# Cross attention scores on a tile's own partitions, two tiles in turns, in two pieces of keys

### What does this kernel compute?

```python
# x: [16, 112, 256], context: [16, 375, 256], 16 heads of 16 features
x = _layernorm(x + self_attention(x))
Q = split_heads(x @ Wq.T + bq)
K = split_heads(context @ Wk.T + bk)
V = split_heads(context @ Wv.T + bv)
scores = einsum('bhsd,bhnd->bhsn', Q, K) / 4
topk_scores, topk_indices = top_k(scores, 32)
sparse_weights = softmax(topk_scores)
context_out = einsum('bhsk,bhskd->bhsd', sparse_weights, take(V, topk_indices))
x = _layernorm(x + context_out @ Wo.T + bo)
x = _layernorm(x + experts(x))
```

### What was edited?

The scores of a tile are computed by a matmul over only those partitions that hold its heads: 32 where they lie in one group of 32, 64 where they lie in one half, else all 128 (`rows_of`). The tiles are taken in a new order, `TILE_ORDER`, so that the two tiles of a pair read different partitions (0-31 with 32-63, 64-95 with 96-127, 0-63 with 64-127); only the pair of tiles 3 and 10 reads all 128 in both. Each tile's keys come in two pieces, 188 and 187, and the pieces of the two tiles alternate: tile 0 piece 0, tile 1 piece 0, tile 0 piece 1, tile 1 piece 1. ScalarE's copy into `pT` goes to the place of the tile in the new order; all else is as it was.

```diff
--- before.py
+++ after.py
@@ -36,11 +36,22 @@
 G0_USES = ["qk", "sc0", "sc2", "pt0", "pt2", "pv", "aoT", "k0", "q", "v01"]
 G1_USES = ["v", "sc1", "sc3", "pt1", "pt3", "ao", "proj", "k1", "x1T", "v2"]
 G2_USES = ["coT", "x2T", "up0", "up2", "up4", "up6"]
+KSPLIT = 188
+TILE_ORDER = [0, 2, 4, 6, 1, 5, 3, 10, 8, 12, 7, 9, 11, 13]
 Z_USES = ["pv", "co", "wo", "r1", "up1", "up3", "up5", "up7"]
 Y_USES = ["logits", "wT", "wbcA", "wbcB", "y"]
 
 
 FIRST = 3
+
+
+def rows_of(t):
+
+    first, last = P * (t % (len(TILE_ORDER) // DC)), P * (t % (len(TILE_ORDER) // DC)) + P - 1
+    lo, hi = HD * (first // T), HD * (last // T) + HD
+    for size in (QUAD, 2 * QUAD, P):
+        if lo // size == (hi - 1) // size:
+            return slice(size * (lo // size), size * (lo // size) + size)
 
 
 class Seq:
@@ -427,7 +438,8 @@
             def probs_out(seq, s, j):
                 t = 2 * s + j
                 act.wait_ge(t_filled, seq.at(TILES, t + 1))
-                copy(pT[:, :, P * t:P * t + P],
+                first = P * TILE_ORDER[t]
+                copy(pT[:, :, first:first + P],
                      t_ps[0:KC, 0:KCH * P].rearrange("p (c r) -> p c r", c=KCH)).then_inc(t_drained, 1)
 
             def self_exp(A, g):
@@ -802,11 +814,15 @@
             def scores(seq, s):
                 for j in range(2):
                     wait(pe, s_drained[j], seq.at(PAIRS, s))
-                for j in range(2):
-                    t = 2 * s + j
-                    c = t // TPC
-                    lhs = qd[seq.par][:, c, :, :].rearrange("p h t -> p (h t)")[:, P * (t % TPC):P * (t % TPC) + P]
-                    mm(s_ps[j][:, 0:NK], [(lhs, kT[seq.par][:, c, :])]).then_inc(s_filled[j], 1)
+                for part in range(2):
+                    keys_ = slice(KSPLIT * part, min(NK, KSPLIT * part + KSPLIT))
+                    for j in range(2):
+                        t = TILE_ORDER[2 * s + j]
+                        c, rows = t // TPC, rows_of(t)
+                        lhs = qd[seq.par][rows, c, :, :].rearrange("p h t -> p (h t)")[:, P * (t % TPC):P * (t % TPC) + P]
+                        ins = nc.tensor.matmul(s_ps[j][:, keys_], lhs, kT[seq.par][rows, c, keys_], start=True, stop=True)
+                        if part == 1:
+                            ins.then_inc(s_filled[j], 1)
 
             def probs(seq, s, j):
                 pe.wait_ge(p_ready, seq.at(TILES, 2 * s + j + 1))
```

### Where does the old version spend its time?

How to read it: one execution, slowest core, us unless ns; L and a number is a source line. 1 busy time by engine, 2 the same in 40 slices (tenths; PEclk the granted TensorE clock), 3 DMA queues, 4 the chain that set the end, 5 groups by cost and what they waited for, 6 DMA issues and landing times.

```text
span 1247.5 us, 26896 instructions
## 1 busy us (share of the span) xinstructions
PE 1141.2 (91%) x8452; PEld 952.8 (76%) x8452; DVE 1032.5 (83%) x3175; ACT 804.2 (64%) x1982; POOL 461.4 (37%) x710
## 2 busy tenths in 40 slices
PE   3758699999998999989998999989998999999797
PEld 2446588888887888878887888878887888877685
DVE  0299999999997999979998799979998799999410
ACT  1244577686867677666766767666767668685542
POOL 2022225344342525235342524334252433534133
PEclk8878899999999999999998999989999999999798
DMA  3042000000101010010101000010101001000000
GB/s 107 24 195 103 5 25 6 8 26 5 29 4 30 2 29 5 9 27 5 29 2 31 4 22 11 6 30 1 32 2 30 5 6 28 5 6 5 1 5 4
DMA packets 23712, 28.33 MB, mean 23 GB/s; under 512 B 14488, under 2 KB 20352, under 8 KB 23296
## 3 DMA queue, kind: packets, MB, share of 16 engines
q1 hardware_dynamic: 22240, 16.63, 5.1%
q10 hardware_dynamic: 1312, 9.73, 1.9%
HBM read 20.83 MB, written 1.84 MB: 18 GB/s over the span
## 4 chain that ended last, share of the span: by engine, by line
PE 60%; DVE 16%; ACT 11%; issue 9%; POOL 2%; SPq 1%; DMA 1%; DVEq 0%; POOLq 0%; ACTq 0%
PE y_ps L829 17%; PE g L763 12%; PE s_ps L763 7%; PE z_ps L763 6%; DVE topn L645 6%; DVE left L653 6%; PE z_ps L841 5%; PE t_ps L815 5%; ACT hid L460 2%; PE g L799 2%; ACT L579 2%; ACT L576 2%; ACT e_all L424 1%; PE g L841 1%; DVE ln_st L683 1%
## 5 line engine op out<-in xcount | busy, mean ns | idle before, releaser
L653 DVE MATCH_REPLACE8 left<-topn,left 128x375 f32<-128x375 f32 x672 | 353.3, 533 | 0.0
L645 DVE MAX8 topn<-left 128x8 f32<-128x375 f32 x672 | 344.4, 540 | 3.8
L328 POOL TENSOR_TENSOR e_all<-e_all,e_left 128x375 f32<-128x375 f32 x224 | 216.5, 988 | 126.1 <-ACT e_left L416 126.1
L829 PE MATMUL y_ps<-ew_s,hid 128*112 128x256 f32 x1024 | 240.3, 385 | 0.0
L399 ACT ACTIVATE pT<-t_ps 125x384 f32<-125x384 f32 x224 | 112.7, 503 | 160.4 <-PE t_ps L815 158.9
L829 PEld LDWEIGHTS y_ps<-ew_s,hid 128*112 128x112 f32 x1024 | 177.0, 179 | 39.6 <-issue 5.2
L639 DVE MAX8 top<-s_ps 128x8 f32<-128x375 f32 x224 | 117.3, 549 | 67.7 <-PE s_ps L763 63.1
L763 PE MATMUL s_ps<-kT,qd 128*128 128x375 f32 x448 | 166.1, 494 | 3.8 <-DMA qd<-attT 3.8
L321 POOL TENSOR_TENSOR nmax<-top,minus_one 128x2 f32<-128x2 f32 x112 | 21.4, 191 | 400.4 <-DVE top L639 400.0
L347 POOL TENSOR_TENSOR hid<-hid,gate_bc 128x448 f32<-128x448 f32 x128 | 141.2, 1135 | 28.6 <-ACT gate_bc L399 28.6
L815 PEld LDWEIGHTS t_ps<-ident,e_all 128*125 128x125 f32 x672 | 102.4, 193 | 49.7 <-issue 31.1
(11 more groups left out here) (128 smaller groups left out, 1556.1 us busy)
## 6 DMA issues: line engine op xcount, KB each, us to landing
ew_s<-in_ew ACTq DMA_DIRECT2D x2, 4096.0 KB
ctxT_s<-in_ctxT SPq DMA_DIRECT2D x16, 375.0 KB, 3.6
qd_self<-qk_s SPq DMA_DIRECT2D x128, 14.0 KB, 1.8
qd<-attT SPq DMA_DIRECT2D x128, 14.0 KB, 1.8
x<-in_x SPq DMA_DIRECT2D x16, 112.0 KB, 2.1
x0T<-in_xT SPq DMA_DIRECT2D x16, 112.0 KB, 2.1
out_x<-xo SPq DMA_DIRECT2D x16, 112.0 KB, 1.9
wqkv_s<-in_wqkv SPq DMA_DIRECT2D x1, 768.0 KB, 4.9
```

The lines of the kernel that those rows point to most:

```text
L328: nc.gpsimd.tensor_tensor(e_all[p][:, j, :], e_all[p][:, j, :], e_left[:, j, :], ALU.subtract)\
L645: found[j] = step(nc.vector.max(topn[:, j, :], left[p][:, j, :]))
L653: ins = nc.vector.match_replace(left[p][:, j, :], topn[:, j, :], left[p][:, j, :], LOWEST)
L829: last = nc.tensor.matmul(y_ps[0:T, 0:D], hid[:, e, c, :], ew2_s[:, e, c, :], start=False, stop=(e == NE - 1 and c == HC - 1))
```

### How fast was the old version?

| | before |
|---|---|
| time, median of 3 (lowest, highest) | 1251.7 us (1251.04, 1258.05) |
| span of the profiled execution | 1247.5 us |
| TensorE matmul busy | 1141.2 us (91%) |
| TensorE weight load busy | 952.8 us (76%) |
| VectorE busy | 1032.5 us (83%) |
| ScalarE busy | 804.2 us (64%) |
| GpSimd busy | 461.4 us (37%) |
| mean granted TensorE clock | 0.959 |
| score matmuls (L763, `s_ps`) | 448, 166.1 us busy |
| VectorE idle before the first max of a pair (L639) | 67.7 us, 63.1 of it until a score matmul |

### Faster or slower?

Faster: a run takes 1.5% less time than it did.

| | before | after |
|---|---|---|
| time, median (lowest, highest) | 1251.72 us (1251.04, 1258.05) | 1231.65 us (1226.25, 1238.85) |
| ratio, 95% interval | | 0.9846 (0.98 to 0.9891) |
| span of the profiled execution | 1247.5 us | 1237.0 us |
| TensorE matmul busy | 1141.2 us | 1117.7 us |
| score matmuls | 448, 166.1 us busy | 896, 112.7 us busy |

The ratio stands for 19 us (1251.7 x 0.0154), with its interval 14 to 25.

The account below looks back on a forecast made before the run. TensorE was taken to bound the steady part (busy 145.65 of 150 us), VectorE close behind. 96 pairs x 0.5 us made 48 us of TensorE time; 70% counted, 34 us off, gave 1218 us, range 1198 to 1252.

Parts of the forecast that it names:

- the overlap that it rested on: Score matmuls on TensorE: two tiles reading different partitions run side by side, a pair taking four slots of 0.16 us.
- the saving per pair: Score matmuls: 0.38 to 0.62 us, say 0.5, saved in six of seven pairs; tiles 3 and 10 gain nothing.
- The analogy: 32 matmuls of 112 columns writing different output partitions take 0.90 us, 28 ns each instead of 110; row strips may behave so.
- eight pieces in series: Score matmuls of a pair: eight pieces of 188 columns, about 0.16 us each, take 1.3 us in series, no more than now.
- the weight loads set the pace: Score matmuls of a pair: eight loads of 128 columns at 0.11 us each would make a pair at most 0.88 us.
- its slower rival: The array empties between full reads and strips, and strips don't overlap: 1268 us; slower by over 1% had chance 0.09.
- the 48 predicted: TensorE time saved over 16 sequences: 96 pairs x 0.5 us = 48 us.
- The 70% of TensorE's saving: Share of TensorE's 48 us saving counted as reaching the kernel's time: 34 us off.
- the two limits named: VectorE can take up only its own wait for scores; some pairs will wait for ScalarE's copies or the pair's probabilities.
- The way to a slower kernel that was named: Array empties at each full-to-strip change, strips don't overlap: 112 x 0.15 us, 1268 us; slower by over 1% 0.09.
- its two gaps of 0.1 us: In the slower case each pair gains two gaps of perhaps 0.1 us where the array empties between full reads and strips.

### Why was the prediction right, and which of its terms were wrong?

The forecast was 34 us off the time, 1218 us. By the ratio 19 us came off (1231.65 us), which lies in the range of 1198 to 1252 us; that range was wide enough to hold no gain at all. The direction and the overlap that it rested on were right, the saving per pair was about twice too large.

The main cause: score matmuls that read different partitions (32 or 64 each) run side by side on TensorE, which shortens a pair of tiles from 1.26 to 0.83 us. With all 128 partitions read again and all else of the change kept, the kernel took 1251.0 us, ratio 0.9998 (0.9975 to 1.0021): all of the gain, 19 us, is due to the strips. Strips that could not run side by side made the kernel slower (1266.4 us), so it is the overlap that gains.

- That two tiles which read different partitions run side by side held. The analogy was a row of the kernel before, 32 matmuls of 112 columns in 0.90 us that write different output partitions; the changed kernel's halves start in twos, 6 or 7 ns apart. The Trainium skill, "TensorE: Matmul & The Clock Gate", section "Measured speedup vs the span model" of Part 3, counts about 4 ns of issue for each further tile that runs alongside; this trace shows 6 or 7 ns between the starts, nearly that.

- That eight pieces in series cost no more than four long ones held: with full reads a pair took 1.27 us in two pieces each, against 1.26 in one.

- A pair of strips was to take 0.64 us, or up to 0.88 if the weight loads set the pace. That was the right place by a wrong reason. The pair came out at 0.83 us, but with one piece of 375 keys, that is with half of the loads, it was 0.83 too. The four slots take 0.64 us as counted; the other 0.2 is a part of what the switch between full reads and strips costs.

- The saving per pair, 0.5 us, was mis-sized, and this is the term that failed: it held no price for changing from full reads to strips and back, which the prediction had only in its slower rival. The overlap itself gives 0.63 us (1.26 to 0.63). The switch takes back 0.39: 0.094 ahead of the first strip, 0.104 between the first two slots, 0.094 behind the last and 0.102 behind the next matmul. With both tiles on the same half of the partitions in four of the seven pairs, so that nothing overlapped, the same 0.39 us came on top of a full pair (1.464 us from the pair's first start to the next work's instead of 1.272, and 0.2 around it), and the kernel took 1266.4 us (ratio 1.0122). Net a pair saves 0.24 us ahead of the `t_ps` transposes and 0.28 ahead of those of the heads (0.58 against 0.44 us instead of 0.52 against 0.33). Over 96 pairs that is about 24 us of TensorE time, half of the 48 predicted; the page shows 23.5 (1141.2 to 1117.7), though such totals also differ by some 5 us between runs of nearly the same kernel (1112.8 with the pieces of a tile one after the other). The Trainium skill, "TensorEngine Tiling (Array Packing)", section "Key Properties", says that changing the tiling mode drains TensorE. The runs are in line with that: there and back cost 0.39 us.

- This price could have been read from the kernel before. Its attention products write strips of 32 output partitions, and the three `t_ps` transposes right behind them took 0.52 us, those behind full matmuls 0.33 (chain of waits before):

```profile
704.02 0.33 PE t_ps L815 x3
...
718.81 0.90 PE g L841 x32
719.72 0.52 PE t_ps L815 x3
```

  It also has one fp32 matmul that reads only 8 partitions (`y_ps<-eb_s,gateT`). By its single records the first half starts 0.203 us behind the full matmul ahead instead of 0.109, and its two halves and the next one take 0.307, 0.304 and 0.306 us to the next start instead of 0.216: 0.36 us for there and back.

- The 70% of TensorE's saving that was to reach the end came near as a sum (19 of 24 us), and that is partly luck: it is the mean of pairs that count in full and pairs that count for almost nothing. Of the two limits named, VectorE's wait for scores was not the one: from 200 to 1100 us it was 43.8 us before and 51.4 after, so it was not used up. The other, that some pairs will then wait for ScalarE's copies, was: TensorE's waits for two such copies rose from 4.5 to 14.6 us in that stretch. It depends on where in a sequence a pair lies. Pairs 1, 2 and 4 lie in a stretch of some 42 us in which the chain of waits is TensorE from end to end; strips in these alone took 17 us off (ratio 0.9863, 0.9822 to 0.9905) and 0.83 us off a sequence, all of the 0.8 us that TensorE saves there, and those waits stayed at 4.8 us. Pairs 5, 6 and the next sequence's 0 lie where the chain runs mostly through other engines, here in the kernel after:

```profile
714.40 0.43 DVE xo L692
...
725.31 1.04 ACT kT L492 x2
...
729.83 0.84 PE s_ps L823 x8
...
735.35 1.68 ACT hid L472
...
739.90 0.56 PE t_ps L831 x3
```

  That stretch, from the end of the part that is TensorE alone to its return, took 25.5 us after (714.40 to 739.90) and 25.6 before:

```profile
580.91 0.43 DVE xo L680
...
606.52 0.56 PE t_ps L815 x3
```

  Pair 6 lies on this chain itself (the piece at 729.83), but what it saves is waited away behind it. Strips in pairs 0, 5 and 6 alone left the time as it was, 1249.4 us, ratio 0.9998 (0.9977 to 1.002), though each of the pairs 5 took 0.84 instead of 1.28 us: of the 0.7 us that TensorE saves on three pairs, a sequence kept 0.13, and its waits for ScalarE's copies rose to 13.9 us, from 4.4 with full reads everywhere.

- The way to a slower kernel that was named (TensorE empties at each change between full reads and strips, and strips don't overlap: 0.15 us for each of 112 pairs, 1268 us) has a real price in it, and at 0.39 us a larger one than its two gaps of 0.1 us; its sum took 0.15 and all 112 pairs, though only 96 change. It was outweighed because the strips overlap. That the kernel without overlap came out at 1266.4 us, near that 1268, says little: strips were in four of seven pairs there.

- Two parts of the change are idle: one piece of 375 keys instead of two took 1231.6 us, and the pieces of a tile one after the other instead of in turns took 1233.4 us in one execution, a sequence 67.50 us against 67.46.

What stays open: an undisturbed sequence is 0.93 us shorter, and sixteen times that is 15 us, within the interval of 14 to 25; where the other 4 of the 19 us arise, or whether they are noise, was not traced. Pairs 0, 5 and 6 give 0.13 us of a sequence when shortened and seem to cost 0.48 when lengthened by the switches. Of the 0.48, 0.38 lies behind pair 6; the rest was not split between pairs 0 and 5.

### What carries over to other kernels?

Matmuls with a short contraction gain by being laid on different partitions next to each other in the program; count the overlap in full, then take off the switch from full reads and back (0.39 us here, so a group of matmuls must save more than that, and it should pay to put as much work as possible between two switches, which no run here tried). Look in the trace for the first full matmuls behind any partial ones: their lengthened piece shows a good part of this price (0.19 of the 0.39 us here). Before adding up savings over all stretches, follow the chain of waits over one round of the pipeline and count only the places where the engine that is relieved is the chain.

### What did the runs show of the hardware that was not expected?

- A switch from matmuls over 128 partitions to matmuls over 32 or 64 and back cost 0.39 us in fp32 (0.34 where the transposes of the heads came next), the same with two strips side by side and with one strip alone, and the same in size for halves of 188 and of 375 columns (a pair 0.834 and 0.829 us).
- Matmuls on different partitions did not wait for each other's place in the program: with all pieces of one tile ahead of the other's, the second tile's first half started 13 ns after the first tile's first half (469.563 and 469.576 us), long before the first tile's second piece (469.985). The Trainium skill, "TensorE: Matmul & The Clock Gate", section "The mechanism" of Part 3, has matmuls start and end strictly in program order; this trace differs, and the measurement decides.
